# A sine-weighted attention block in fp32: one head per partition, four engine passes per sine, and half of the sums moved to TensorE

## Chip, cores and metric

One Trainium2 chip, all 8 of its cores, each with 8 of the 64 images. The metric is the device time of the slowest core in microseconds, as the median of several executions.

## What is computed

Each image is cut in 36 patches of 768 numbers (tokens). Everything is float32.

```python
h = patches @ W_proj.T + b_proj + pos_emb              # 36 x 256 per image
x = layernorm(h)
q, k, v = x @ Wq.T + bq, x @ Wk.T + bk, x @ Wv.T + bv  # 16 heads of 16
sim = q @ k.T / sqrt(16) / (abs(temperature) + 0.1)
scores = sum(alpha[h, f] * sin(2*pi*sim / freq[f] + phi[h, f]) for f in range(5))   # freq 31, 37, 41, 43, 47
w = sigmoid(scores);  w = w / (w.sum(-1) + 1e-10)
h = h + layernorm((w @ v) @ Wo.T + bo) * gamma + beta
x = layernorm(h)
y = gelu(butterfly(x @ W_exp + b_exp) + up_bias)       # 1024 wide, ten 2x2 stages with weights
h = h + butterfly(y) @ W_con + b_con + down_bias       # ten more stages
```

[...]

## The kernel before

A core has 288 tokens, in three tiles of 96 (`TT`). The butterflies are folded into the weights while attention runs: GpSimd and VectorE grow the factors (`grow`), an engine places them as 32x32 blocks on diagonals of 128x128 matrices (`place_matrices`, `diag`), TensorE multiplies (`fold_up_low`, `fold_down_high`, then after a trip through DRAM `fold_up_high`, `fold_down_low`).

Tokens: `tokens` multiplies patches with `w_tok`; VectorE adds a row `pos` which GpSimd has made of the position table and the bias (L748), then statistics, GpSimd's inverse root (L752), `normed`. `ln_turn` transposes, `project` makes q and k.

Scores: heads stand in two groups (`HG`) of eight. `scores(hg)` keeps 32 keys of an image (`MAINK`) on 32 partitions with two heads beside each other along the columns (`qm`, L372), and the four remaining keys of all eight heads in one further tile (L381). So a row of scores `s` is 648 columns wide, and a column range stands for another head than the next: alpha and phi differ in three parts (`UPARTS`).

The chain: ten steps (`CHAIN`), a step for each frequency and group. A step is made of `arguments` on ScalarE (first 288 columns) and `other_arguments` on GpSimd (288 and 72, L791), `round_argument` on GpSimd (L799, adds 12582912.0), `fraction` on VectorE (L916), `sine` on ScalarE (L638), and `accumulate` on VectorE (three parts, L929 and L931). After five steps `sigmoid`.

Values: `main_values` and `rest_values` on TensorE, then copies by ScalarE, VectorE and GpSimd (`spread_v`, `spread_vr`) put v in block form with a column of ones, so that `values` (L417, L422) gives numerator and denominator at once, tokens on partitions. `divide` has reciprocals of 16 numbers a partition; `turn_out` transposes back; `out_proj`.

The rest: a layernorm of the result, the residual, another layernorm, then for eight blocks m `hidden(m)` (L499), `gelu(m)`, `contract(m)` (L506), and the result is added and stored. `keep_clock` issues products whose result is not used.

The order on each engine is written out by hand, each engine has a program of its own, and they meet at semaphores. Six PSUM banks turn in the order of `turn_order` (`open_turn` waits until the bank's former contents are drained); two are held. All loads are issued from SyncE.

## Time and profile before

| | us |
|---|---|
| median of 3 runs | 115.56 (115.31 to 116.47) |
| span of the profiled execution, core 2 (the page's core) | 123.5 |
| span of the profiled execution, core 3 | 112.0 |
| medians of the two dies | 112.1 and 115.6 |

The page describes the slowest core of one execution. That execution has spans, not a time of its own like the runs. Engine names in the rows: PE is TensorE, PEld its weight loads, DVE VectorE, ACT ScalarE, POOL GpSimd. A float32 matmul shows as two MATMUL and two LDWEIGHTS instructions; so x64 in a row is 32 matmuls. An x2 in a timeline row joins neighbours of different size where both come from one line, and "mean ns" is of one instruction.

### The profile page before, as it was taken

The page shows a single profiled execution, that of the slowest core. Times are in us where ns is not written, and L with a number is a line of the kernel's source. Part 1 is how long each engine was busy: PE and PEld are TensorE (multiplying, and loading weights), DVE is VectorE, ACT ScalarE, POOL GpSimd, SP SyncE. Part 2 cuts the span into 40 slices and gives each one's busy share as a digit, 9 for nine tenths or more (in the row PEclk, how much of TensorE's full clock was granted, in tenths as well). Part 3 has the DMA queues.
Part 4 walks back from the last instruction along what each step waited for, and adds up shares of the span by engine and source line. Part 5 has one row for each costly group of instructions (what it writes and reads, how often), then busy time and mean ns, then how long its engine had stood idle before and what let it go on. Part 6 is the DMA issues. An engine that isn't in the chain of part 4 may idle for free.

```text
span 123.5 us, 1989 instructions; the slowest of 8 cores (110.9 to 123.5 us)
## 1 busy us (share of the span) xinstructions
PE 98.0 (79%) x568; PEld 71.2 (58%) x568; DVE 53.9 (44%) x154; ACT 49.1 (40%) x98; POOL 47.1 (38%) x74
## 2 busy tenths in 40 slices
PE   2879169999840699980099999999799997999990
PEld 3756046866620588950055474555479796677770
DVE  5015174455099666899869330112129533000002
ACT  0000008688901977799997621010000240622210
POOL 7930441153894999999699000000002200000000
PEclk9999955999998559996555555555555569999999
DMA  3997999979926800945500000000000010000002
GB/s 24 256 231 144 288 325 362 229 128 307 167 61 168 173 0 0 223 122 142 197 3 0 0 0 0 0 0 0 0 5 0 1 1 0 0 0 8 0 0 96
DMA packets 6544, 11.30 MB, mean 92 GB/s; under 512 B 1669, under 2 KB 5030, under 8 KB 6022
## 3 DMA queue, kind: packets, MB, share of 16 engines
q1 hardware_dynamic: 6534, 11.18, 37.0%
q8 instruction: 5, 0.08, 0.3%
q14 instruction: 5, 0.04, 0.1%
HBM read 8.78 MB, written 2.40 MB: 91 GB/s over the span
## 4 chain that ended last, share of the span: by engine, by line
PE 46%; DMA 15%; SPq 9%; issue 9%; DVE 9%; ACT 5%; POOL 4%; DVEq 0%; POOLq 0%; ACTq 0%
DMA f_down_low<-in_down_low 15%; SPq L275 9%; PE bank L417 8%; PE bank L422 8%; PE bank L499 6%; PE bank L506 6%; PE bank L492 6%; PE bank L446 5%; DVE acc L931 3%; PE bank L485 3%; PE bank L332 2%; PE bank L458 2%; ACT v_main L597 2%; POOL n L799 2%; DVE diag_up_high L849 1%
## 5 line engine op out<-in xcount | busy, mean ns | idle before, releaser
L791 POOL TENSOR_SCALAR u<-s,inv_freq,turns 128x288 f32<-128x288 f32 (+1 forms) x20 | 17.9, 904 | 1.5 <-DVE n L916 1.5
L417 PE MATMUL bank<-v_main,acc 128*36 128x68 f32 x64 | 10.7, 323 | 6.7 <-ACT v_main L597 6.7
L341 PE MATMUL bank<-w_tok,xT 128*96 128x256 f32 x36 | 11.0, 469 | 5.4 <-DMA xT<-in_x 5.2
L417 PEld LDWEIGHTS bank<-v_main,acc 128*36 128x36 f32 x64 | 6.7, 166 | 13.2 <-issue 13.2
L757 POOL TENSOR_TENSOR rstd<-var,half_pow 96x3 f32<-96x3 f32 x2 | 1.7, 862 | 28.8 <-DVE var L873 28.8
L931 DVE SCALAR_TENSOR_TENSOR acc<-n,small,acc 128x288 f32<-128x288 f32 (+1 forms) x24 | 11.7, 541 | 0.8 <-ACT n L638 0.6
L341 PEld LDWEIGHTS bank<-w_tok,xT 128*96 128x96 f32 x36 | 6.9, 201 | 8.9 <-issue 6.3
L470 PE MATMUL bank<-w_con,diag_down_high 128*128 128x256 f32 x16 | 6.3, 562 | 5.8 <-ACT s L597 5.8
L422 PE MATMUL bank<-v_rest,acc 32*36 32x136 f32 x32 | 10.6, 433 | 0.0
L638 ACT ACTIVATE n<-n 128x648 f32<-128x648 f32 x10 | 7.5, 747 | 7.7 <-DVE n L916 7.7
L916 DVE SCALAR_TENSOR_TENSOR n<-n,u 128x648 f32<-128x648 f32 x10 | 8.4, 844 | 4.3 <-POOL n L799 4.2
L499 PE MATMUL bank<-xnT,w_up 128*128 128x288 f32 x32 | 8.8, 408 | 0.9 <-DVE xnT L849 0.9
L506 PE MATMUL bank<-gT,w_down 128*128 128x288 f32 x32 | 8.8, 408 | 0.1
L470 PEld LDWEIGHTS bank<-w_con,diag_down_high 128*128 128x128 f32 x16 | 4.5, 297 | 7.2 <-issue 6.2
L799 POOL TENSOR_SCALAR n<-u 128x648 f32<-128x648 f32 x10 | 7.5, 752 | 2.9 <-DVE acc L931 1.1
L597 ACT ACT_TABLE_LOAD x1 | 1.3, 1283 | 18.3 <-DVE grown_up_low L902 18.3
L458 PE MATMUL bank<-diag_down_low 128*128 128x128 f32 x40 | 6.6, 336 | 2.2 <-POOL diag_down_low L802 2.2
L1112 DVE TENSOR_TENSOR u<-bank,hT 128x288 f32<-128x288 f32 x2 | 0.9, 458 | 16.0 <-PE bank L506 15.9
L458 PEld LDWEIGHTS bank<-diag_down_low 128*128 128x128 f32 x40 | 6.4, 253 | 2.1 <-issue 2.1
L492 PE MATMUL bank<-w_con,diag_down_low 128*128 128x256 f32 x16 | 7.5, 653 | 0.0
L499 PEld LDWEIGHTS bank<-xnT,w_up 128*128 128x128 f32 x32 | 6.0, 190 | 2.6 <-issue 1.1
L506 PEld LDWEIGHTS bank<-gT,w_down 128*128 128x128 f32 x32 | 6.0, 190 | 2.1 <-issue 0.5
(110 smaller groups left out, 167.8 us busy)
## 6 DMA issues: line engine op xcount, KB each, us to landing
w_exp<-in_w_exp SPq DMA_DIRECT2D x1, 1028.0 KB, 15.1
up_scratch<-half_up SPq DMA_DIRECT2D x1, 1028.0 KB, 9.9
w_exp<-up_scratch SPq DMA_DIRECT2D x4, 257.0 KB, 4.7
w_attn<-in_w_attn SPq DMA_DIRECT2D x2, 512.0 KB, 17.1
w_con<-in_w_con SPq DMA_DIRECT2D x1, 1024.0 KB, 15.3
down_scratch<-half_down SPq DMA_DIRECT2D x4, 256.0 KB, 4.0
w_con<-down_scratch SPq DMA_DIRECT2D x1, 1024.0 KB, 5.5
xT<-in_x SPq DMA_DIRECT2D x3, 288.0 KB, 6.9
```

Source lines behind the costliest of these rows:

```text
L275: sp.dma_start(dst, src).then_inc(loaded[name], 16)
L341: ins = pe.matmul(b[0:TT, 0:E], xT[:, tt, k, :], w_tok[:, k, :], start=(k == 0), stop=(k == KC - 1))
L417: pe.matmul(out, acc[:, hg, par * MAIN + img * TOK:par * MAIN + (img + 1) * TOK], v_main[:, img, 2 * hg + par, :].rearrange("p (h w) -> p ...
L422: ins = pe.matmul(b[rows, c0:c0 + HPG * VW], acc[band, hg, q0:q0 + TOK], v_rest[band, quad, hg].rearrange("p h w -> p (h w)"), start=False ...
L458: pe.matmul(held[1][:, E:E + P], matrix("down_low", 0), matrix("down_low", 1), start=True, stop=True)
L470: ins = pe.matmul(b[:, j * E:(j + 1) * E], matrix("down_high", 2 * c + j), w_con[:, 2 * c + j, :], start=True, stop=True)
L492: ins = pe.matmul(b[:, j * E:(j + 1) * E], matrix("down_low", 2 * c + j), w_con[:, 2 * c + j, :], start=True, stop=True)
L499: ins = pe.matmul(b[:, 0:TOKENS], w_up[:, k, m * P:(m + 1) * P], xnT1[:, k, :], start=(k == 0), stop=(k == EC - 1))
L506: ins = pe.matmul(held[ek][:, 0:TOKENS], w_down[:, m, ek * P:(ek + 1) * P], gT[:, m, :], start=(m == 0), stop=(m == NB - 1))
L791: pool.tensor_scalar(u[:, c % 2, columns], s[:, hg, columns], inv_freq[:, f:f + 1], turns[:, at:at + 1], ALU.mult, ALU.add).then_inc(u_oth ...
L799: pool.tensor_scalar(n[:, c % NBUF, :], u[:, c % 2, :], 1.0, ROUND, ALU.mult, ALU.add).then_inc(rounded, 1)
L931: ins = dve.scalar_tensor_tensor(out=dst, in0=src, scalar=al, in1=dst, op0=ALU.mult, op1=ALU.add)
```

## The change

- Tiles are 108, 108 and 72 tokens (three, three and two images). Position and bias enter as one more matmul of 37 rows (`early`), and the statistics read PSUM. The patches and `small` move up among the loads, and ScalarE issues three of them.
- Scores: partition = head (two heads in each band of 32 partitions, 16 keys each); `scores(hg)` is 32x32 tiles only. So one phi and one alpha per partition serve all 648 columns. The temperature goes into q.
- A step of the chain is: `round_argument` on GpSimd, from `s` straight to an integer tile; `fraction` on VectorE; `sine` on ScalarE, with phi as its bias; and `accumulate` on VectorE in the first five steps. In the last five, `feed_sum` on TensorE multiplies with diagonal matrices of alpha (`alphas`) and adds in PSUM.
- Values: computed in 32x64 pieces for every band (`value_rows`), drained by four instructions (`drain_v`). `weigh` has 96 matmuls of 32x32 tiles for the numerators, transposed already, and six wide ones with `same` for the denominators; `divide` is elementwise on 128x288, and there is no `turn_out`.
- GpSimd does all growths and places a matrix set by one instruction (`place_matrices`). The up_high and down_low sets come after the chain.
- TensorE: `fold_up_low` moves behind `scores(0)`, `fold_up_high` and all of `fold_down_low` behind `out_proj`. Banks are assigned by a table (`TURNS`). The second `keep_clock` is gone.

```diff
+TURNS += [(("fold", 1, c), (3, 2, 4, 3)[c], 1) for c in range(4)]
+TURNS += [(("acc", h), h, 0) for h in range(HALVES_I)]
...
+            def feed_sum(f):
+
+                pe.wait_ge(sin_ready, NF + f + 1)
+                for half in range(HALVES_I):
+                    out = open_turn(pe, "acc", half) if f == 0 else banks[turn[("acc", half)][0]]
+                    ins = pe.matmul(out[:, 0:HCOLS], alphas[:, f, :],
+                                    g[:, (NF + f) % NBUF, half * HCOLS:(half + 1) * HCOLS],
+                                    start=(f == 0), stop=(f == NF - 1))
...
+            def weigh(hg):
+
+                pe.wait_ge(weights_ready, hg + 1)
+                out = open_turn(pe, "num", hg)
+                for img in range(IMGS):
+                    half, slot = divmod(img, SLOTS)
+                    for c in range(CHUNKS):
+                        for b in range(BANDS):
+                            pe.matmul(out[band(b), image(img)], v_blk[band(b), img * CHUNKS + c, hg, :],
+                                      acc[band(b), hg, main_cols(img, c)], start=(c == 0), stop=False,
+                                      skip_group_check=True)
...
             for c in range(CHAIN):
-                sine(c)
-                if c + 2 < CHAIN:
-                    arguments(c + 2)
-                if c == 0:
-                    drain_scores(1)
...
+                if c < 4:
+                    for blk in range(2 * c, 2 * c + 2):
+                        drain_up_low(blk)
+                sine(c)
+                if c == 3:
+                    drain_scores(1, 0)
+                if c in (6, 7):
+                    for j in range(2):
+                        drain_down_high(2 * (c - 6) + j)
...
+                pool.tensor_scalar(n[:, c % NBUF, :], s[:, hg, :], 1.0 / FREQS[f], turns[:, c:c + 1],
+                                   ALU.mult, ALU.add).then_inc(rounded, 1)
...
+                done = c - NBUF + 1
+                if 0 < done <= NF:
+                    dve.wait_ge(acc_done, done)
+                elif done > NF:
+                    dve.wait_ge(acc_fed, done - NF)
+                dve.scalar_tensor_tensor(out=g[:, c % NBUF, :], in0=s[:, hg, :], scalar=1.0 / FREQS[f],
+                                         in1=n[:, c % NBUF, :], op0=ALU.mult, op1=ALU.subtract).then_inc(frac_ready, 1)
...
+                drain(dve.tensor_scalar(den[:, hg, :], b[:, 0:TOKENS], 1e-10, None, ALU.add), "den", hg)
+                wait_drained(dve, "den", hg)
+                dve.reciprocal(rden[:, hg, :], den[:, hg, :]).then_inc(rden_ready, 1)
```

On TensorE, between the second group's scores and the hidden layer, there stood before (diag sets, `w_con` and `w_exp` are the folds; `v_main`, `v_rest` and `acc` the value products, whose pairs of rows repeat eight times for each group):

```order
L381 MATMUL bank<-qT,k_rest 32x36 x8
L470 MATMUL bank<-w_con,diag_down_high 128x256 x8
L393 MATMUL bank<-w_attn,x_main 128x256 x4
L403 MATMUL bank<-w_attn,x_rest 128x256 x4
L478 MATMUL bank<-diag_up_high,w_exp 128x128 x16
L440 MATMUL bank<-row_bo,ones_row 96x256 x3
L417 MATMUL bank<-v_main,acc 36x4x17 x2
L422 MATMUL bank<-v_rest,acc 36x136
```

and now from the second group's scores on (`x_keys` are the keys of the values, `g` the sines, `v_blk` and `v_rest` the values, `small` and `same_slot` the masks of the denominators):

```order
L414 MATMUL psum<-qT,k_rest 32x36 x16
L431 MATMUL psum<-w_attn,x_keys 32x64 x128
L440 MATMUL psum<-w_attn,x_keys 32x64 x16
L526 MATMUL psum<-w_con,diag_down_high 128x256 x8
L450 MATMUL psum<-g,alphas 128x324 x10
L466 MATMUL psum<-acc,v_blk 32x36 x8
L470 MATMUL psum<-acc,v_rest 32x36 x4
```

The up_high fold left the place ahead of the value products; it now stands behind the output projection with the other two:

```order
L502 MATMUL psum<-w_attn,oT 108x256 x2
L502 MATMUL psum<-w_attn,oT 72x256
L534 MATMUL psum<-diag_up_high,w_exp 128x128 x16
L541 MATMUL psum<-w_exp,diag_up_high 128x1 x8
L548 MATMUL psum<-w_con,diag_down_low 128x256 x8
```

On GpSimd, from the first roundings to the end of the chain, three rows a step stood ten times before (`u` the arguments, `n` the rounded ones, `v_rest` values in block form):

```order
L768 TENSOR_TENSOR grown_down_low<-f_down_low,grown_down_low 128x256
L791 TENSOR_SCALAR u<-s,inv_freq,turns 128x288
L791 TENSOR_SCALAR u<-s,inv_freq,turns 128x72
L799 TENSOR_SCALAR n<-u 128x648
L778 TENSOR_TENSOR v_rest<-vr,small 128x8x16 x2
```

and now one row a step, with the growth and placement of one set between the groups:

```order
L829 TENSOR_SCALAR n<-s,turns 128x648 x5
L798 TENSOR_SCALAR grown_down_high<-f_down_high 128x16
L801 TENSOR_TENSOR grown_down_high<-f_down_high,grown_down_high 128x32
L801 TENSOR_TENSOR grown_down_high<-f_down_high,grown_down_high 128x64
L801 TENSOR_TENSOR grown_down_high<-f_down_high,grown_down_high 128x128
L801 TENSOR_TENSOR grown_down_high<-f_down_high,grown_down_high 128x256
L808 TENSOR_TENSOR diag_down_high<-grown_down_high,small 128x1024
L829 TENSOR_SCALAR n<-s,turns 128x648 x5
```

The argument pairs are gone from GpSimd, and six instructions have come between its fifth and sixth rounding.

## Rows read from the trace of the kernel before

**Rows 1.** Cores: span and granted clock; last, the page's clock line (core 2).
```profile
core 2: 123.5 us, clock 0.765
core 3: 112.0 us, clock 0.862
...
PEclk9999955999998559996555555555555569999999
```

**Rows 2.** Core 3, stages: span, busy time by engine, clock, DMA; last, TensorE alone.
```profile
33.10:53.70 20.60, 13.68 (x70) 11.27 (x68) 16.74 (x34) 12.55 (x29) 17.73 (x23) 0.83 0.46 106
53.70:69.80 16.10, 9.51 (x48) 4.89 (x48) 11.95 (x24) 14.03 (x20) 11.34 (x14) 0.50 0.22 67
69.80:93.00 23.20, 21.20 (x137) 15.52 (x136) 10.82 (x39) 3.87 (x8) 1.72 (x2) 0.91 0.03 1
93.00:112.00 19.00, 16.00 (x64) 12.00 (x64) 0.92 (x2) 5.07 (x9) 0.00 (x0) 0.99 0.05 17
...
60.20:69.80 9.60, 9.51 (x48) 0.50 0.01 3
```

**Rows 3.** Core 3, timeline of the start: start, length, instruction, wait ahead of it.
```profile
8.94 0.15 DVE L1027 TENSOR_SCALAR inv_temp<-small 128x1 f32<-128x1 f32 x1 [6.00 <-DMA small<-in_small]
...
10.26 0.43 PE L341 MATMUL bank<-w_tok,xT 128*96 128x256 f32 x1 [0.28 <-DMA xT<-in_x]
...
14.29 0.42 DVE L857 TENSOR_TENSOR h<-bank,pos 96x256 f32<-96x256 f32 x1 [2.51 <-POOL pos L748]
...
22.66 0.41 DVE L881 TENSOR_SCALAR xn<-h,mv,rstd 96x256 f32<-96x256 f32 x1 [0.80 <-POOL rstd L752]
```

**Rows 4.** Core 3, timeline of the chain: its start, then one step.
```profile
33.15 1.02 POOL L791 TENSOR_SCALAR u<-s,inv_freq,turns 128x288 f32<-128x288 f32 x2
...
43.22 0.73 POOL L799 TENSOR_SCALAR n<-u 128x648 f32<-128x648 f32 x1 [0.22 <-DVE acc L931]
43.93 2.11 POOL L791 TENSOR_SCALAR u<-s,inv_freq,turns 128x288 f32<-128x288 f32 x2
...
44.06 0.84 DVE L916 SCALAR_TENSOR_TENSOR n<-n,u 128x648 f32<-128x648 f32 x1 [0.97 <-POOL n L799]
44.81 1.32 DVE L931 SCALAR_TENSOR_TENSOR acc<-n,small,acc 128x288 f32<-128x288 f32 x3
44.99 0.74 ACT L638 ACTIVATE n<-n 128x648 f32<-128x648 f32 x1 [0.81 <-DVE n L916]
...
46.26 0.73 POOL L799 TENSOR_SCALAR n<-u 128x648 f32<-128x648 f32 x1 [0.22 <-DVE acc L931]
```

**Rows 5.** Small matmuls, timeline: two rows of core 3, one of core 4.
```profile
31.18 1.20 PE L372 MATMUL bank<-qm,kT 32*32 32x72 f32 x64 [0.61 <-ACT s L597]
32.31 0.35 PE L381 MATMUL bank<-qT,k_rest 128*32 128x36 f32 x16
...
33.17 1.47 PE L372 MATMUL bank<-qm,kT 32*32 32x72 f32 x41 [1.60 <-issue]
```

**Rows 6.** Core 3, groups by line: busy time and mean ns, idle before.
```profile
L642 ACT ACT_TABLE_LOAD x2 | 2.6, 1283 | 1.7 <-DVE acc L931 1.7
...
L986 DVE RECIPROCAL rden<-den 100x16 f32<-100x16 f32 x4 | 0.9, 252 | 0.2
L768 POOL TENSOR_TENSOR grown_up_high<-f_up_high,grown_up_high 128x256 f32<-128x256 f32 x1 | 0.7, 722 | 0.0
L768 POOL TENSOR_TENSOR grown_up_high<-f_up_high,grown_up_high 128x128 f32<-128x128 f32 x1 | 0.5, 453 | 0.0
L1033 DVE RECIPROCAL inv_temp<-inv_temp 128x1 f32<-128x1 f32 x1 | 0.2, 164 | 0.1
```

**Rows 7.** Wide matmuls: one group, three timeline rows of core 3, core 2's chain.
```profile
L478 PE MATMUL bank<-diag_up_high,w_exp 128*128 128x128 f32 x32 | 3.7, 275 | 0.0
...
82.63 1.51 PE L446 MATMUL bank<-w_attn,oT 128*96 128x256 f32 x6 [0.71 <-DVE oT L849]
83.81 1.09 DVE L1006 BATCH_NORM_STATS2 stats<-bank 96x6 f32<-96x256 f32 x3 [1.33 <-PE bank L446]
85.67 1.97 PE L492 MATMUL bank<-w_con,diag_down_low 128*128 128x256 f32 x8
...
109.00 0.97 PE bank L499 x4
```

More of the change, by code:

```diff
@@ new lines, with turn_table @@
+TURNS += [(("ub",), 2, 1)]
+TURNS += [(("down", c), (7, 0, 1, 5)[c], 1) for c in range(4)]
+TURNS += [(("hT", 0), 6, 1), (("hT", 1), 2, 1)]
+TURNS += [(("lnT", 1, 0), 7, 1), (("lnT", 1, 1), 0, 1), (("lnT", 1, 2), 1, 1)]
+TURNS += [(("m1", m), (5, 6, 2, 7, 0, 1)[m % 6], 1) for m in range(NB)]
+TURNS += [(("y", 0), 3, 1), (("y", 1), 4, 1)]
+def turn_table():
+    table, fills, drains = {}, [0] * 8, [0] * 8
+    for name, bank, parts in TURNS:
+        table[name] = (bank, drains[bank], fills[bank] + 1, drains[bank] + parts)
+        fills[bank] += 1
+        drains[bank] += parts
+    return table
@@ L740, in _ @@
                 drain_residual(ek)
+            for tt in range(NT):
+                drain_ln(1, tt)
             act.wait_ge(hid_ready, 1)
@@ L1064, in _ @@
[L1064 to L1069 removed]
+                    dve.wait_ge(loaded["small"], 16)
+                    temperature()
+                if tt == 1:
+                    constants()
+                token_normed(tt)
+            for hg in range(HG):
+                drain_k(hg)
+            drain_scores(0, 1)
             fraction(0)
[L1071 removed]
@@ L1102, in _ @@
-            variances(2)
-            for tt in range(NT):
-                normed(2, tt)
-            for tt in range(NT):
-                drain_ln(tt)
+                if c < NF:
+                    accumulate(c)
+            drain_v()
+            for hg in range(HG):
+                divide(hg)
+            dve.wait_ge(loaded["gamma"], 16)
+            stat(1, 0)
+            stat(1, 1)
+            mean(1, 0)
+            variance(1, 0)
+            stat(1, 2)
+            mean(1, 1)
+            variance(1, 1)
```

1082 lines of the change are left out of this document (517 added, 565 removed).

## Prediction

> **What bounds the kernel now.** I read the spans of the cores first. Core 3 shows 112.0 us, while core 2, which the page describes, shows 123.5: its granted TensorE clock is at half (0.5 of full speed, 1.2 GHz) from about slice 19 to 31 of 40 [rows 1]. So the sum below is made on core 3. Its 112.0 and the median of the runs, 115.56, leave 3.6 us; the profile gives no time of its own for that execution, so 3.6 is taken as what lies around a span.
>
> Next I cut core 3 by stage [rows 2]. Up to 69.8 the sine chain holds GpSimd, VectorE and ScalarE, and TensorE is granted 0.50. From 69.8 TensorE is the bound: 21.2 of 23.2 us busy up to 93.0 and 16.0 of 19.0 after it.
>
> One pass of the chain shows why it is long [rows 4]. GpSimd's rounding (L799) of one pass and the next start 3.04 us apart (43.22 and 46.26). A pass costs GpSimd an argument pair (L791) and a rounding (0.73), VectorE a fraction (L916, 0.84) and three accumulations (L931, 1.32 together), ScalarE an argument and a sine (L638, 0.74). The L791 pair takes 1.02 us at 33.15, when VectorE has nothing with two tensor operands, and 2.11 at 43.93, beside L916 and L931: GpSimd beside such an instruction takes about double.
>
> Ahead of that, GpSimd's sum of position and bias keeps VectorE from the first tile until 14.29, though all of x0 and x1 had come by 10.26; the third tile is normalized at 22.66 [rows 3].
>
> **Start of the program.** Position and bias become a matmul, so that wait goes, and `small` is late next. Before, it was the fourth load: by the shapes 1167 KB, all in by 8.9; x1 made it 1456 KB by 10.26 [rows 3], so 288 KB take 1.3 us. Now `small` is the seventh, 1868 KB over two queues: 12.1. GpSimd waits for it and makes alphas (640 elements) and four masks ahead of the first inverse root. Its two-operand instruction costs 0.45 at 128 and 0.72 at 256 elements [rows 6], 2.1 ns for each more: 1.5 for alphas, 1.8 for the masks. First inverse root 16.2, first tile normalized 16.7, the others 2.8 (constants stand between) and 2.3 later: 21.8, against 23.1. TensorE idles from 13 to 17, so I charge the projections half clock: 8 x 0.485 (two rows of four instructions in 0.97 [rows 7]) is 3.9 at full, 7.8 at half, and about 6.5 of it stand ahead of scores. The k copies are longer (four each on two engines). scores(0) starts at 28.9, as before (29.1).
>
> **Price of a small matmul.** 32 matmuls of 72 columns took 1.20 us (37 ns each), 8 of 36 columns 0.35 (44 ns, ends included) [rows 5]. Half the columns of the first gives 19 as lower end, 44 is the upper; I take 27 ns. So scores(hg), now 96, costs 2.6 us, the 144 value matmuls 3.9, the 96 of weigh(hg) 2.6. If the four bands of value matmuls did not run beside each other, each would cost 64/288 of 0.485, 108 ns: 15.5 us, the upper end of that term. At half clock an instruction of the first kind took 36 ns instead of 19 [rows 5].
>
> The Trainium skill, page "TensorE: Matmul & The Clock Gate", section "Wait — 56ns, not 53.3ns?", says that two matmuls never start closer than about 25 ns, however small. This trace has 64 in 1.20 us, 19 ns apart, in 32x32 tiles, so the rule does not hold for them here. By the rule a float32 matmul (two instructions) would cost 50 ns and the sum be about 10 us more, 116.
>
> **The chain.** The scores leave PSUM in two copies; first rounding at 32.0 (first argument at 33.15 before). A pass is now four instructions: rounding from s to an integer, fraction, sine, and in the first group an accumulation. The rounding: 0.73 without pointer scalars, and 360 elements in two pieces with them 1.02 [rows 4]; I take 0.95 alone and 1.8 beside VectorE. Ends: 0.73 and 1.5 alone, since no row has an integer output. VectorE: 0.84 + 0.84. A pass is 1.8, with the start-up the fifth rounding ends at 38.6. Then GpSimd grows down_high (16 to 256 elements: 0.22, 0.25, 0.32, 0.45, 0.72, in all 2.0) and places it in one instruction of 1024 elements, 2.3 (ends 1.4, at the 1.4 ns per element of the rounding with pointers, and 4.6 beside VectorE). Partly beside VectorE: 5.1, to 43.7. fraction(5) is queued ahead of accumulate(4) on VectorE, so that waits too, and ScalarE's sine behind it. Passes 5 to 9 have no accumulation: 1.25 each, last rounding 49.9, last sine 51.6 if nothing else holds.
>
> TensorE does hold. fold_down_high(3) reuses the bank of (0), which ScalarE empties only after the seventh sine, at 48.9, and feed_sum(0) is queued behind. A feed is 2 x 324 columns: 1.1. Fractions 8 and 9 wait for feeds 0 and 1. At full clock the last sine ends at 53.5, at half at 56; I take 54.5, and feeds done at 56.0. ScalarE's table load (1.28 [rows 6]) and sigmoid (0.74) overlap VectorE's four value drains (1.9) and GpSimd's v_rest (1.3): weigh(0) at 57.0.
>
> **Values to the output projection.** Before, the first half of the value products held TensorE from 60.2 to 69.8 at half clock [rows 2], and four flips stood in the way. Now weigh is 2.6 and the denominators 2 x 288 and 4 x 72 columns, 1.45: 4.1. With the bias row 1.3 and weigh(1) 4.1, gaps 0.5: 67.0. divide(1) is on the path: sum 0.5, reciprocal of 288, product 0.5. The reciprocal of 16 elements took 0.252, of one 0.164 [rows 6]: 5.9 ns each, 1.85 (lower end 0.5, like another pass over 288). 3.2, to 70.2; out_proj(1) 1.5 [rows 7]: 71.7.
>
> **The tail.** fold_up_high (3.7, L478), the bias fold (half its instructions, 1.9) and four down folds (twice L492's 1.97, less one end: 3.5) [rows 7] all stand behind out_proj(1): 9.1, to 80.8. They hide VectorE's two normalizations, which took 83.81 [rows 7] to some 92 and now run from 71 to 81. GpSimd's two growths and placements (8.6 from 57, beside the divisions more) end by 68. Then flips, transposes and drains, 2.3: first hidden matmul at 83.2, before 93.0. From there nothing changes: 19.0 [rows 2]. The gelu table load goes, but it lay beside matmuls: nothing.
>
> Sum: 32.0 to the first rounding, 22.5 to the last sine, 2.5 to weigh, 10.0 to its end, 3.2, 1.5, 9.1, 2.3, 19.0: 102.1 us, with 3.6 around it 105.7: **106 us**, 8% under 115.56.
>
> **Rivals.**
> A. The forecast, 0.60. For it: on core 3 half clock ended with the stage of 128x128 folds [rows 2], and feeds and folds are of that kind. Own range 101 to 111.
> B. Slower: TensorE loses its clock in the gaps around fold_down_high and does not get it back before the folds end, as core 2 had 0.5 for 13 slices [rows 1]; from 60.2 to 69.8 value products did not bring it back. Price, the full-clock cost once more: feeds 2.2, denominators 2.9, bias 1.3, projection 3.0, folds 9.1, flips 1.5, together 20: 126. It decides once more than 10 of the 20 are lost. Against it: folds stand 9 us without a break. 0.11.
> C. Small matmuls bound by issue, all at the 44 ns of the 0.35 us row: scores(0) +1.6, scores(1) and values +4.1 of which 2 show, weigh +3.3: 113. Against it: the 37 ns for twice the columns. 0.08.
> D. GpSimd's rounding at 1.5 alone, 3.0 beside VectorE: first group +6, second +3, less 2 hidden behind feeds: 113. 0.11.
> E. Full clock all along: projections 3 earlier, last sine 1.5 earlier: 101. 0.10.
> That the chain doesn't shrink is not left open: 20 L791 and 10 ScalarE arguments are gone.
>
> **Numbers.** 106 us; 99 to 116 takes in A, C, D, E and B's milder half. A measurement of this kernel tells about 1%. Faster by over 1%: A, C, D, E less 0.05 for C and D at their upper ends, 0.84. Within 1%: those 0.05 and 0.02 of B, 0.07. Slower: 0.09.
>
> **What would show it.** Roundings 1.8 apart from 32, a hole of 5 us, then 1.25 apart; last sine near 54; each weigh near 4.1; reciprocals of 1.85; TensorE without a break from 71.7; first hidden matmul at 83. The forecast is wrong if roundings stand over 2.5 apart (D), small matmuls take 44 ns (C), value rows over 6 us, or PEclk is 0.50 from 57 to 80 (B).

## The result and the profile after

The changed kernel is slower: 129.15 us median of 4 runs (128.30 to 130.37) against 116.02 for the kernel before, ratio 1.113 (95% interval 1.102 to 1.125). On a second chip it took 127.06 us, ratio 1.078 (1.072 to 1.085). The forecast was 106, range 99 to 116. A die that falls to a lower clock makes some executions some per cent longer; ratios, here and below, are made of the others, and where a run had too few of those beside it, no ratio stands.

I begin again with the spans of the cores, here three of the changed kernel, the longest and the shortest among them (core, span, mean granted clock); the other five lie between 120.1 and 124.4.

```profile
core 4: 128.3 us, clock 0.827
core 5: 119.7 us, clock 0.900
core 6: 128.8 us, clock 0.868
```

Before, core 3 took 112.0 [rows 1]. Now the best of eight takes 119.7, and they spread over 9 us. The profiled execution took 130.37 us, so 1.6 lie around its longest span, not the 3.6 of the forecast. I read core 5, the shortest: what is late even there is late everywhere. These are rows of its chain that ended last, in order of time (start, us, what; "issue" is time in which the engine waited for nothing that the profile shows).

```profile
1.50 10.32 DMA early<-in_early
11.96 1.16 PE psum L368 x2
...
35.15 0.81 POOL n L829
...
43.24 0.53 issue
...
44.68 1.63 PE psum L431 x78
46.31 4.96 issue
51.27 3.64 PE psum L431 x128
54.91 0.36 issue
...
67.59 0.33 PE psum L466 x11
68.89 2.07 issue
72.14 2.20 PE psum L479 x4
74.34 0.84 PE psum L483 x8
75.18 1.47 PE psum L495 x6
78.24 2.76 issue
...
81.57 2.22 PE psum L479 x4
83.79 1.22 PE psum L483 x8
85.11 0.47 DVE den L999
...
101.12 3.15 PE psum L555 x12
```

First, the load `early`, issued at 1.50, takes 10.3 us to land, and TensorE's first real product starts at 11.96; before, its first products on tokens started at 6.20 (core 3). Second, TensorE stops five times for 0.4 to 5 us with nothing to wait for, each time inside a run of small matmuls: scores (L407), value_rows (L431) and weigh (L466). Third, the denominators (L479 and L483) take 3.0 and 3.4 us where 1.45 had been charged: they run close behind a stop, and the clock granted over them was 0.65 and 0.57. Groups of waits show the stops by line (engine and line waited at, releaser: us, times, longest), core 5; the third one of L431 is 0.30 us, ahead of its first product. The other seven cores stop at the same products, with 0.9 to 5.7 us each in scores, value_rows and weigh.

```profile
PE psum L431 <- issue: 5.6, 3, 5.0
PE psum L466 <- issue: 4.8, 2, 2.8
```

A stop is not seen only by TensorE. VectorE's ninth fraction waits 7.9 us for a diagonal product (L450) that stands behind value_rows and the fold in TensorE's queue, and ScalarE's last sine ends at 65.2 (core 5, VectorE, timeline). A fraction takes the whole turns, which the rounding found, off the argument of the sine.

```profile
62.34 0.83 DVE L965 SCALAR_TENSOR_TENSOR g<-s,n 128x648 f32<-128x648 f32 x1 [7.87 <-PE psum L450]
```

What brings the stops is in the lines of the DMA queues (packets, MB, share). First the kernel before, then the changed one; the line of PE counts TensorE's passes (PE) and weight loads (PEld).

```profile
PE 98.0 (79%) x568; PEld 71.2 (58%) x568; DVE 53.9 (44%) x154; ACT 49.1 (40%) x98; POOL 47.1 (38%) x74
...
q8 instruction: 5, 0.08, 0.3%
```

```profile
PE 96.1 (75%) x1390; PEld 76.3 (59%) x1390; DVE 39.8 (31%) x90; ACT 37.2 (29%) x70; POOL 44.4 (34%) x70
...
q8 instruction: 11, 0.18, 0.6%
```

A packet of q8 is 16 KB. A float32 matmul is recorded as two passes, each with its weight load; the change takes the passes from 568 to 1390, and the packets from 5 to 11. With 256 instructions (128 passes and their loads) to a packet these counts give 4.4 and 10.9, so q8 is TensorE's, and the run of L431 between two stops, 128 passes, is one packet. On core 5 packets leave at about 41.3, 48.6, 52.8, 68.5 and 78.5 us, and TensorE resumes 2.4 to 2.7 us behind each, at 43.77, 51.27, 55.27, 70.96 and 81.00: from packet to resumption the time hardly changes, and a stop is long when its packet leaves late. The longest stop falls where the store of the half fold fills the DMA engines: the queue lines of core 5 for 42.3 to 48.5 us hold no instruction packet, those for 48.5 to 50.0 hold one, and TensorE resumes at 51.27.

```profile
q1 hardware_dynamic: 1016, 1.04, 100.0%
...
q8 instruction: 1, 0.02, 5.8%
```

The stages of core 5 (window, length, busy time and instructions of PE, PEld, DVE, ACT, POOL, granted clock, DMA share, GB/s) show what else a stop costs: behind the long one the clock was granted at 0.50 (1.2 GHz), and 128 passes of L431 took 3.64 us. On core 3, behind a stop of 2.3 us, the same 128 took 1.99 (the last line, of core 3's timeline).

```profile
48.00:52.00 4.00, 0.73 (x28) 0.73 (x32) 2.29 (x2) 0.79 (x1) 3.62 (x5) 0.79 0.12 19
52.00:57.00 5.00, 4.64 (x180) 4.40 (x173) 2.48 (x3) 0.88 (x2) 3.06 (x2) 0.50 0.93 214
```

```profile
52.41 1.99 PE L431 MATMUL psum<-w_attn,x_keys 128*32 128x64 f32 x128 [2.32 <-issue]
```

The loads in the second window fill the DMA engines too (0.93), and yet the packet of 52.8 us left in it and cost a stop of 0.36 only, so not every transfer holds a packet up.

The tail went as foreseen: `L555` starts its hidden products at 101.12, 16.0 us behind the last denominator, and the rest takes 18.6.

### The profile page after: what moved, and what is told of

It reads as the page before. It is cut to its first block, busy times and chain, and to the rows that moved or that the text cites. A ratio compares the mean times of both kernels' runs of the same rounds, so it can differ in the third digit from the quotient of the medians.

```text
span 128.8 us, 3467 instructions; the slowest of 8 cores (119.7 to 128.8 us)
## 1 busy us (share of the span) xinstructions
PE 96.1 (75%) x1390; PEld 76.3 (59%) x1390; DVE 39.8 (31%) x90; ACT 37.2 (29%) x70; POOL 44.4 (34%) x70
## 4 chain that ended last, share of the span: by engine, by line
PE 63%; issue 16%; DMA 7%; DVE 5%; ACT 4%; POOL 2%; ACTq 0%; DVEq 0%; POOLq 0%
PE psum L375 8%; DMA early<-in_early 7%; PE psum L555 6%; PE psum L563 6%; PE psum L431 5%; PE psum L526 4%; PE psum L479 3%; PE psum L466 3%; PE psum L534 3%; PE psum L392 3%; PE psum L548 3%; PE psum L483 3%; PE psum L407 2%; PE psum L495 2%; PE psum L502 2%
## 5 line engine op out<-in xcount | busy, mean ns | idle before, releaser
L965 DVE SCALAR_TENSOR_TENSOR g<-s,n 128x648 f32<-128x648 f32 x10 | 9.3, 938 | 17.7 <-PE psum L450 11.6
L829 POOL TENSOR_SCALAR n<-s,turns 128x648 int32<-128x648 f32 x10 | 13.3, 1332 | 3.4 <-DVE s L893 2.5
L431 PE MATMUL psum<-w_attn,x_keys 128*32 128x64 f32 x256 | 6.9, 293 | 8.2 <-issue 8.2
L695 ACT ACTIVATE g<-g,angle 128x648 f32<-128x648 f32 x10 | 8.4, 835 | 12.0 <-DVE g L965 12.0
L431 PEld LDWEIGHTS psum<-w_attn,x_keys 128*32 128x32 f32 x256 | 6.2, 159 | 8.8 <-issue 8.8
L375 PE MATMUL psum<-w_tok,xT 128*108 128x256 f32 (+1 forms) x36 | 11.1, 472 | 0.0
L466 PE MATMUL psum<-acc,v_blk 32*32 32x36 f32 x256 | 5.7, 231 | 6.0 <-issue 5.0
L555 PE MATMUL psum<-xnT,w_up 128*128 128x288 f32 x32 | 8.8, 408 | 1.4 <-ACT xnT L649 1.4
L466 PEld LDWEIGHTS psum<-acc,v_blk 32*32 32x32 f32 x256 | 5.1, 137 | 7.5 <-issue 7.5
L375 PEld LDWEIGHTS psum<-w_tok,xT 128*108 128x108 f32 (+1 forms) x36 | 7.1, 205 | 3.8 <-issue 1.4
L563 PE MATMUL psum<-gT,w_down 128*128 128x288 f32 x32 | 8.7, 406 | 0.0
L555 PEld LDWEIGHTS psum<-xnT,w_up 128*128 128x128 f32 x32 | 6.0, 190 | 3.1 <-issue 1.5
L563 PEld LDWEIGHTS psum<-gT,w_down 128*128 128x128 f32 x32 | 6.1, 190 | 1.7
```

The costliest lines, as they stand in the source:

```text
L375: ins = pe.matmul(b[rows_of(tt), 0:E], x[:, k, :], w_tok[:, k, :], start=False, stop=(k == KC - 1))
L431: ins = pe.matmul(outs[img // SLOTS][band(b), at:at + 64], x, w_attn[:, 2, k, 64 * b:64 * b + 64], start=(k == 0), stop=(k == EC - 1), ski ...
L466: pe.matmul(out[band(b), image(img)], v_blk[band(b), img * CHUNKS + c, hg, :], acc[band(b), hg, main_cols(img, c)], start=(c == 0), stop=F ...
L555: ins = pe.matmul(b[:, 0:TOKENS], w_up[:, k, m * P:(m + 1) * P], xnT1[:, k, :], start=(k == 0), stop=(k == EC - 1))
L563: ins = pe.matmul(b[:, 0:TOKENS], w_down[:, m, ek * P:(ek + 1) * P], gT[:, m, :], start=(m == 0), stop=(m == NB - 1))
L695: act.activation(g[:, c % NBUF, :], g[:, c % NBUF, :], ACT.Sin, bias=angle[:, c:c + 1], scale=SIN_SCALE).then_inc(sin_ready, 1)
```

## The experiments

My theory: TensorE runs out of instructions. They come in 16 KB packets, a run of tiny matmuls uses one up faster than the next comes, and it comes later still beside a large transfer. What stands around it (a late `early`, the diagonal products that tie the sines to TensorE, half clock behind each stop) adds to it. Rivals: the stops belong to the operations; TensorE's work alone is the bound; the diagonal products by themselves cost the time.

Time is the median of whole executions, and beside it stands the median span of one core over all executions of the kernel (8 cores each). Issue is the sum of TensorE's "issue" waits of the profiled run, mean of eight cores; last sine likewise, read from the timelines. e1 to e6 and e8 ran on the chip of c_after, e7 and e9 to e11 on another, e12 and e13 on a third, e14 on a fourth; across chips only the ratios are compared. The time of the kernel before is of the executions that ratios are made of, as medians of five groups of its runs.

| kernel | time, us | ratio to before (95%) | core span | issue | last sine |
|---|---|---|---|---|---|
| before | 115.4 to 115.9 | 1 | 112.8 to 113.0 | 0.5 | 66.4 |
| changed, first chip | 129.15 | 1.113 (1.102 to 1.125) | 123.9 | 13.0 | 68.7 |
| c_after, unedited | 127.06 | 1.078 (1.072 to 1.085) | 121.6 | 10.9 | 65.9 |
| e1_early_first | 125.70 | | 119.2 | 12.2 | 64.7 |
| e2_shift16 | 125.67 | | 120.8 | 12.6 | 66.2 |
| e3_store_later | 124.55 | | 120.5 | 10.4 | 61.4 |
| e4_no_feed | 125.63 | | 120.8 | 10.9 | 65.5 |
| e6_spread | 122.64 | 1.059 (1.052 to 1.066) | 117.5 | 7.3 | 62.2 |
| e7_early_spread | 119.13 | 1.033 (1.024 to 1.043) | 114.0 | 7.4 | 59.5 |
| e8_all | 119.11 | 1.025 (1.015 to 1.034) | 115.6 | 4.9 | 61.0 |
| e9_feed_kept | 119.43 | | 114.6 | 4.3 | 62.0 |
| e10_end_clock | 117.05 | 1.005 (0.998 to 1.012) | 113.6 | 5.2 | 62.1 |
| e13_bias_ahead (e10 again) | 118.15 | | 113.2 | 5.0 | 62.4 |
| e12_bias_inside | 117.33 | 1.011 (1.007 to 1.015) | 114.0 | 4.7 | 62.2 |
| e11_fold_between | 129.42 | 1.110 (1.075 to 1.145) | 122.2 | 6.3 | 61.1 |
| e14_drain_last | 115.97 | 1.000 (0.991 to 1.009) | 112.4 | 5.3 | 60.3 |

**c_after.** The control, not edited.

> The changed kernel, not edited, on the chip of the runs beside it, so that edits are compared on one chip. If chips are alike: time 128 to 130 us, median span of a core 123 to 125 us, TensorE 'issue' waits of 10 to 15 us a core. If chips differ (the four edited kernels stood at 124.6 to 125.7 us on theirs, whatever the edit): 125 to 127 us.

It took 127.06 us: the second case. So 125 to 126 us of an edited kernel is no gain by itself; edits are read by the place they should change.

**e1_early_first.**

```diff
-            load("tok_a", w_tok[:, 0:KC // 2, :], t["w_tok"][:, 0:KC // 2, :])
             load("early", early[:, :], t["early"])
+            load("tok_a", w_tok[:, 0:KC // 2, :], t["w_tok"][:, 0:KC // 2, :])
```

> ScalarE issues the loads `early` (the token bias, position table and scale the first TensorE products wait for) ahead of the first half of the token weights. Theory (the start is late because `early` lands at 11.8 us, 3.1 us after the token weights): the first token product moves from 11.96 us to about 9 to 9.5, the first layer-normed rows, the scores and the first rounding each follow by 2 to 3 us, and the whole kernel gains 2 to 3 us. Rival (a small transfer beside the loaded queues takes its 10 us wherever it stands, or the first half of the token weights now lands as late): first token product not before 11.5 us, time within 1 us of the changed kernel. Second rival (TensorE's clock is lower for the start it makes earlier, or an instruction refill falls in another place): start earlier by 2 us or more, but under 1 us of it left at the end.

The theory held at its place: the first token product moved to 8.61 (core 1's timeline), and the first rounding came at 33.1, mean of eight cores, in place of 35.9 in c_after. The time is 1.4 us under c_after's and the median core span 2.4, with issue waits of 12.2 us in place of 10.9. e7 tries the same edit on top of e6.

```profile
8.61 1.15 PE L368 MATMUL psum<-early 37*108 37x256 f32 x2 [3.00 <-DMA early<-in_early]
```

**e2_shift16.**

```diff
-            keep_clock(7, 10)
+            keep_clock(7, 26)
```

> Sixteen more idle products, some 16 to 64 more TensorE instructions, stand in TensorE's wait for `early`; nothing else changes. Theory (TensorE's 'issue' stalls of 2 to 5 us are refills of its instructions, one for each 16 KB block of the program that it has run through): every stall falls on an earlier matmul of the program, by as many matmuls as half of the instructions added: the long one in value_rows, which stands at a certain matmul of it, moves forward in the program by 8 to 32 matmuls, its length stays 4 to 6 us, the time stays within 2 us of the changed kernel. Rival (the stalls belong to the operation: a PSUM write, a tile-size switch, the store in DRAM): each stall stays at the same matmul of value_rows and of weigh.

The rows are value_rows on core 5: first of the changed kernel, then of e2.

```profile
44.68 1.63 PE L431 MATMUL psum<-w_attn,x_keys 128*32 128x64 f32 x79 [0.30 <-issue]
51.27 3.64 PE L431 MATMUL psum<-w_attn,x_keys 128*32 128x64 f32 x128 [4.96 <-issue]
```

```profile
42.54 1.50 PE L431 MATMUL psum<-w_attn,x_keys 128*32 128x64 f32 x47
46.38 3.64 PE L431 MATMUL psum<-w_attn,x_keys 128*32 128x64 f32 x128 [2.34 <-issue]
```

Sixteen idle products are 32 passes, and the stop came 32 passes earlier, 47 in place of 79; the distance of 128 stayed. The stop belongs to the count of instructions, not to the operation. Its length did not stay within the 4 to 6 us foreseen: on core 5 it was 2.3. There the packets of the store were through by about 44.5 us, not 48.5, and the instruction packet left at 43.7; that this made the stop short is my reading. The edit did one thing besides: on cores 1 and 5 the idle products reached almost up to the first token product, and the first twelve passes on `w_tok` took 2.84 us in place of the changed kernel's 4.2 and 4.4. This is the run that settled what a stop is.

**e3_store_later.**

```diff
             for blk in range(NB):
                 wait_drained(sp, "fold", 0, blk)
+            wait_filled(sp, "v", 2)
             sp.dma_start(up_dram...
```

> SyncE's store of the folded upper half (up_scratch<-half_up), which fills the DMA engines from 43.9 to 48.5 us in the changed kernel, waits in addition until TensorE has filled the last bank of value rows. Theory (the 5 us stall of TensorE in value_rows is an instruction refill that waits behind that store's packets): the stall there shrinks to 2 to 3 us on most cores, value_rows end 2 to 3 us earlier; the halves read back from the scratch come 5 to 10 us later, but are not waited for until the folds at the end, so the time falls by 1 to 3 us. Rival (the stall is not the store's): the stall stays 4 to 6 us and the time within 1 us; if the read back is waited for after all, the time rises.

Waits of core 0, c_after and then e3 (whose lines stand one lower: L432 is value_rows, L467 weigh).

```profile
PE psum L431 <- issue: 6.4, 2, 4.0
...
PE psum L466 <- issue: 4.5, 2, 2.3
```

```profile
PE psum L467 <- issue: 6.5, 2, 5.6
...
PE psum L432 <- issue: 1.8, 3, 1.1
```

The longest stop in value_rows shrank to 1.1 us (on the eight cores to 1.1 to 2.0, from 2.0 to 4.5 in c_after), and the last sine came 4.5 us earlier. But the chain of stores and loads that the edit delayed now lay beside weigh(0), and a stop of 5.6 us stood there (4.2 to 6.2 on the eight cores, where c_after had 2.1 to 3.2). The long stop goes where the transfers go: contention is shown, and the remedy was only half one.

**e4_no_feed.** The second group is accumulated by VectorE, `feed_sum` and its banks go.

```diff
-            for f in range(NF):
-                feed_sum(f)
...
-                if c < NF:
-                    accumulate(c)
+                accumulate(c)
```

> The second group of heads is accumulated by VectorE too, as the first is, in place of the diagonal products on TensorE: half of one part of the change undone, everything else left. Theory (a sine slot was free only once TensorE had done its product, and TensorE was late by its refills and value rows: VectorE's wait of 7.9 us at 62.3 us): that wait goes, VectorE does 5 more accumulations of 1.25 us, the last sine ends about 59 to 61 us in place of 65.2, the weigh(1) and all behind it moves only as far as TensorE (value rows to 57.4, fold 61.2, weigh(0)) lets it: 4 to 7 us off the time. Rival (TensorE is the bound on the whole stretch 43 to 85 us, the sines only waited with it): last sine earlier by 4 us or more, but the end of weigh(1) by under 2 us, time within 2 us. Second rival (accumulating on VectorE is what bounds the stretch, as the change supposes): time rises by 3 to 6 us.

None of the three came: time and last sine (65.5) equal those of c_after. The wait of 7.9 us went, and five accumulations of 0.9 to 1.4 us took its place; weigh(0) then waited for GpSimd's spread value rows, 6.8 us on core 0, behind VectorE's drain. So the diagonal products were neither a gain nor the cause of the loss here.

**e5_before_small.** The number of instructions by itself, in the kernel before. The products share a bank with an open output sum and change it, so the kernel's output is not the right one.

```diff
+            def small_run(products):
+                for i in range(products):
+                    rows = slice(32 * (i % 4), 32 * (i % 4) + 32)
+                    pe.matmul(held[1][rows, E:E + 36], ident[rows, 0:32], ident[rows, 0:36], start=True, stop=True,
+                              skip_group_check=True)
```

> The kernel before, with 128 idle 32x32 matmuls on 36 columns (512 TensorE instructions, the form of those of the change) put in at each of two places where its TensorE waits: behind the second scores (33.7 to 40 us) and behind the bias row (53 to 60 us). It leaves nothing out. Theory (instructions come in 16 KB blocks, each fetch takes some 2 to 3 us from request to resumption, and tiny matmuls eat a block in under 2 us): each run of 128 shows one or two 'issue' waits of 1 to 3 us, none of which the kernel before has, so a run takes 4 to 8 us in place of 128 x 19 ns = 2.4 us. Rival (the stalls belong to operations of the changed kernel only, not to the number of instructions): both runs go through in 2.4 to 3.5 us without an 'issue' wait of over 0.5 us.

Core 0, timeline of TensorE, both runs (L463).

```profile
34.66 0.65 PE L463 MATMUL bank<-small 32*32 32x36 f32 x50
35.62 0.40 PE L463 MATMUL bank<-small 32*32 32x36 f32 x20 [0.31 <-issue]
37.25 1.91 PE L463 MATMUL bank<-small 32*32 32x36 f32 x128 [1.23 <-issue]
42.08 1.11 PE L463 MATMUL bank<-small 32*32 32x36 f32 x58 [2.91 <-issue]
...
57.59 2.28 PE L463 MATMUL bank<-small 32*32 32x36 f32 x247
63.27 0.27 PE L463 MATMUL bank<-small 32*32 32x36 f32 x9 [3.40 <-issue]
```

The theory holds without any operation of the change: 128 passes between stops again, and 1.2 to 3.4 us for each; on core 1 4.4 and 5.0. The last run shows the other side: 247 passes went in 2.28 us, 9 ns each (18.5 a matmul), as long as instructions were there. The first run took 8.5 us (34.66 to 43.19), the second 5.95, where the price of a small matmul alone gives 2.4. The time rose from 115.4 to 118.8 us (one execution), although both runs stand where TensorE waits.

**e6_spread.** The half stores taken away from the runs of small matmuls.

```diff
             for blk in range(NB):
                 wait_drained(sp, "fold", 0, blk)
-            sp.dma_start(up_dram...half_up[:, :, :]).then_inc(up_stored, 16)
-            sp.wait_ge(up_stored, 16)
+                sp.dma_start(up_dram...[:, blk, :], half_up[:, blk, :]).then_inc(up_stored, 16)
+            sp.wait_ge(up_stored, 16 * NB)
+            wait_filled(sp, "v", 2)
...
             sp.wait_ge(down_stored, 16 * DIAG)
+            wait_filled(sp, "num", 1)
```

> The stores and loads of the half folds are moved away from TensorE's runs of small matmuls: the upper half is stored in eight pieces, each as soon as its block is drained (from about 37 us), read back only when TensorE has filled the last bank of value rows, and the lower half is read back only after the sums of weigh(1). Theory (a refill behind megabyte transfers takes 5 to 6 us, one beside quiet DMA about 2): the stalls in value_rows and in weigh fall to about 2 us each, 'issue' waits of a core go from 10 to 15 us to 6 to 9 us, time falls by 3 to 5 us against the unedited kernel of the same chip. Rival (the stores only meet the stalls by chance): sum of issue waits within 1.5 us of the unedited kernel's, time within 1 us. Danger: the lower half read back late makes the last folds wait (0 to 2 us).

Waits of core 0 (L434 is value_rows, L469 weigh):

```profile
PE psum L469 <- issue: 3.5, 2, 2.6
...
PE psum L410 <- issue: 1.9, 4, 0.9
...
PE psum L434 <- issue: 1.7, 2, 1.5
```

4.4 us off the time, 4.1 off the median core span and 3.6 off the issue waits, as expected; by the ratios (1.078 and 1.059) it is 2.2 us, under the expected 3 to 5.

**e7_early_spread.** e6 with e1's edit.

```diff
             load("early", early[:, :], t["early"])
+            load("tok_a", w_tok[:, 0:KC // 2, :], t["w_tok"][:, 0:KC // 2, :])
```

> `early` loaded first on top of the spread stores, and nothing else. Theory (both are losses of their own, one at the start, one in the refills): 2 to 3 us below the spread stores alone (122.6 us), so 119.5 to 121 us, first rounding at 33 to 34 us in place of 36. Rival (the start is won back or lost by the sine chain or the clock): within 1 us of 122.6.

By the ratios (1.059 and 1.033) 2.9 us under e6, within the expected 2 to 3; the first rounding came at 32.9 in place of 36.0, the last sine 2.7 earlier. The late load is a loss of its own.

**e8_all.** e7 with e4, and with the fold of the upper high half ahead of weigh(0).

```diff
-            spread_v_rest()
             for h in ("up_high", "down_low"):
...
+                if h == "up_high":
+                    spread_v_rest()
...
+            pe.wait_ge(loaded["up_back"], 16 * DIAG)
+            pe.wait_ge(diag_ready["up_high"], 1)
+            for ek in range(EC):
+                for c in range(2):
+                    fold_up_high(ek, c)
             pe.wait_ge(v_drained, HG * PAR)
             pe.wait_ge(v_rest_ready, 1)
             weigh(0)
```

> All remedies together: `early` loaded first, the spread stores, the second group accumulated by VectorE, and the upper high half placed by GpSimd ahead of the spread value rows and folded by TensorE ahead of weigh(0), in the wait for the sines, with the value rows drained by VectorE after the eighth accumulation. Theory: early 3 to 4 us, stores 3 to 4 us, the fold taken off the end 3.6 us, no wait of a sine for TensorE 1 to 3 us: 10 to 13 us below the unedited kernel of the same chip, near 114 to 118 us, level with the kernel before. Rival (TensorE's refills and low clock bound everything, so that remedies share one gain): 5 to 8 us below. In neither case is it faster than the kernel before by over 2%: some 7 to 9 us of refills are left.

8.0 us under c_after, 6.2 by the ratios: the rival's 5 to 8. Its ratio can't be told from that of e7, which has neither of its two further edits. Ahead of weigh(0) the fold now waited 4.5 us for its read back on core 0 and 3.8 for GpSimd's matrices on core 3. At the end, from out_proj(1) to the first hidden product, core 3 took 11.7 us in place of e7's 12.7, though a fold of 3.7 us had left: it had been hidden work in the wait for the layer norms. And the first twelve hidden passes took 4.6 us there in place of 3.2.

**e9_feed_kept.** e8 with the diagonal products kept; the fold stands behind them. Against e8:

```diff
+            for f in range(NF):
+                feed_sum(f)
...
-                accumulate(c)
+                if c < NF:
+                    accumulate(c)
                 if c == 7:
                     drain_v()
```

> As the kernel with all remedies, but the second group is accumulated by the diagonal products on TensorE, as the change has it, and the upper high half is folded behind them. It tells what that part of the change is worth when TensorE is not held up by refills behind the stores. Theory (the products were late only through TensorE's stalls; by themselves they save VectorE 1.25 us a frequency): last sine 1 to 2 us earlier than the 61 us of the kernel with all remedies, time 1 to 3 us under its 119.1 us. Rival (the coupling itself costs): last sine at 62 us or later, time 119 to 122 us.

The theory failed, and the rival's numbers came: last sine 62.0, time 119.4. Part of that was my own: as in e8, VectorE's four value drains (1.8 us) stood ahead of its last fraction (e14 takes this up).

**e10_end_clock.**

```diff
                 turn_residual(ek)
+            keep_clock(3, 12)
             for tt in range(NT):
                 ln_turn(1, tt)
```

> As the one before it, with twelve idle 128x128 products ahead of the last flips, as the kernel before the change has them. Theory (TensorE idles behind the layer norms from 89 to 94 us and its first hidden products then run at half clock, 4.58 us in place of 3.15): the first twelve hidden products fall to 3.2 to 3.6 us, time 1 to 1.5 us lower. Rival (twelve products end before the clock is decided, or push the flips back): within 0.5 us.

Core 3: of e9, then of e10.

```profile
92.26 5.37 PE L558 MATMUL psum<-xnT,w_up 128*128 128x288 f32 x12 [0.64 <-ACT xnT L652]
```

```profile
87.94 2.89 PE L517 MATMUL psum<-idle 128*128 128x128 f32 x24
...
92.14 3.15 PE L558 MATMUL psum<-xnT,w_up 128*128 128x288 f32 x12 [0.81 <-ACT xnT L653]
```

2.2 us there, and 2.4 us off the time (1.0 off the median core span): with the idle products the granted clock stayed at 1.00 on core 3 (2.4 GHz), where e9 had 0.57 over its first hidden products. The changed kernel itself didn't need them, for its folds filled that gap.

**e11_fold_between.** e10 with the last fold moved.

```diff
             out_bias_row()
+            pe.wait_ge(loaded["down_back"], 16)
+            pe.wait_ge(diag_ready["down_low"], 1)
+            for c in range(4):
+                fold_down_low(c)
             weigh(1)
```

> As the one before it, with the fold of the lower low half (16 products, 3.7 us at full clock, 32 TensorE instructions per product pass) between weigh(0) and weigh(1) in place of behind the output projection, and the lower half read back at once. Theory (a refill is hidden where few instructions take long): the 'issue' wait of weigh(1), 2 us, goes to under 0.5 us; as the fold leaves the wait for the layer norms at the end, where it cost nothing, the time stays within 1.5 us. Rival (a refill costs its 2 us wherever its block begins): the wait stays at 1.5 us or more, time 2 to 4 us up.

12.4 us slower than e10, far outside both. Core 1 of e11, TensorE, timeline:

```profile
79.69 0.19 PE L472 MATMUL psum<-acc,v_rest 32*32 32x36 f32 x1 [1.20 <-issue]
...
93.19 1.19 PE L364 MATMUL psum<-small,h 108*128 108x108 f32 x6 [4.06 <-DVE h L1026]
94.18 5.26 PE L516 MATMUL psum<-idle 128*128 128x128 f32 x24
```

The stop in weigh(1) stayed at 1.20. The fold had covered TensorE's wait for the layer norms; without it TensorE stood still for 4.1 us, the clock was granted at 0.51 behind it, the twelve idle products took 5.26 us in place of 2.89, and the flips stood behind them. Against core 1 of e10, out_proj(1), with the fold of 3.7 us now ahead of it, started 3.8 us later (85.94), the hidden products 6.7 later (100.75), and from 105 us on the hidden layer ran at 0.83 of the clock, 2.3 us longer. And the read back, no longer delayed, met weigh(0): on core 5 a stop of 4.7 us stood there, with its packet issued at 70.3 only.

**e12_bias_inside and e13_bias_ahead.** Six wide products of 1.5 us inside the block of small ones, or ahead of it.

```diff
+                    if hg == 1 and img == 3:
+                        out_bias_row()
                 close_turn(ins, "num", hg)
...
             weigh(0)
-            out_bias_row()
             weigh(1)
```

> As the kernel with end clock, feed kept, spread stores and `early` first, with the bias row's six wide products (1.5 us) issued inside weigh(1), behind its fourth image, in place of ahead of it. Theory (TensorE asks for the next block of 128 matmul passes on entering the one before, so that only work that stands inside the block of small passes can hide the fetch; the fold ahead of weigh(1) stood outside it): the 'issue' wait of weigh(1), 1.2 to 1.8 us, goes to 0 to 0.3 us, first reading of the second denominators 1.2 us earlier, time 1 to 1.5 us lower than the same kernel with the row ahead, run beside it. Rival (a block border costs its 1.2 us however long the block took, as it did with the fold ahead): the wait stays at 1 us or more and the time within 0.4 us.

> The same kernel with the bias row ahead of weigh(1), run again beside the other on one chip, as its partner: 116.5 to 117.5 us, 'issue' wait in weigh(1) 1.2 to 1.8 us on most cores, and 0 to 1% over the kernel before.

Core 1, the row behind the stop in weigh(1), of e12 and of e13:

```profile
74.19 0.23 PE L473 MATMUL psum<-acc,v_rest 32*32 32x36 f32 x4 [0.87 <-issue]
```

```profile
75.24 0.23 PE L473 MATMUL psum<-acc,v_rest 32*32 32x36 f32 x4 [1.19 <-issue]
```

At this place the wait was 0.9 to 2.1 us on the eight cores of e13 and 0 to 0.9 in e12, but on four cores of e12 a second stop of 0.3 to 0.7 stood ahead of the row. Cores 2 and 6 gained nothing in sum (1.6 and 0.9 us, against 1.5 and 0.9), and the time shows no gain (117.33 and 118.15, core spans 114.0 and 113.2). In e13 on this core the packet went out at 72.9 and TensorE resumed at 75.2, 2.4 us later; in e12 at 71.4 and 74.2, 2.8. So there is no fixed price to a border, and work inside the block hides some of it; not the whole 1.5 us, and why is open.

**e14_drain_last.** e10 with the value drains behind the last fraction again.

```diff
-                if c == 7:
-                    drain_v()
+            drain_v()
...
+                    if ek == EC - 1 and c == 1:
+                        pe.wait_ge(v_drained, HG * PAR)
                     fold_up_high(ek, c)
```

> As the kernel with `early` first, spread stores, the fold of the upper high half ahead of weigh(0) and the end clock, but VectorE drains the value rows behind its last fraction again, not ahead of it (that had put 1.8 us on the sine chain: last sine 62 us with the order changed, 59.5 us without), and only the last quarter of the fold waits for the drain. Theory (the order was right, the place of the drain was the loss): last sine 59 to 60 us, weigh(0) at 64 to 65 us in place of 67, time 1.5 to 2.5 us under its 117.0 us, so 114.5 to 115.5 us: 0 to 1.5% faster than the kernel before. Rival (weigh(0) waits for the fold and for GpSimd's spread value rows instead): last sine earlier by 2 us, weigh(0) by under 1 us, time within 0.5 us of 117.

115.97 us, ratio 1.000 (0.991 to 1.009). Last sine 60.3, weigh(0) at 65.5 in place of 67.1, mean of eight cores: between the two expectations, since the last diagonal product and the fold now stood ahead of it. The interval overlaps that of e10 (1.005), so a gain of this edit in time is not shown. The best form of the change that I found equals the kernel before; none is shown to beat it.

## Why the prediction was wrong

On core 5 the sum can be laid beside its steps; the terms between the marks are what counts.

| step | forecast | core 5 |
|---|---|---|
| first rounding | 32.0 | 35.2 |
| to the last sine | 22.5 | 30.0 |
| to weigh(0) | 2.5 | 2.4 |
| two weighs and the bias row | 10.0 | 17.4 |
| divide and out_proj(1) | 4.7 | 4.9 |
| folds | 9.1 | 8.8 |
| to the hidden products, and tail | 21.3 | 21.0 |
| span | 102.1 | 119.7 |

Three steps failed and carry nearly the whole of these 17.6 us.

- **"Price of a small matmul".** While instructions last, the 27 ns taken were about right: without their stops the two weighs took 2.5 and 2.2 us (2.6 charged), a matmul of e5 18.5 ns, one of the value rows 31 at full clock (64 columns; 1.99 us for 64). What was missing is that it was priced as if instructions were always there. The sum has 2.6 us for each scores, 3.9 for the value rows and 2.6 for each weigh; on core 5 the stops add 5.9 us in the first stretch (0.5, 5.0 and 0.4, all in its chain that ended last) and 4.8 in the second. e2, e3, e5 and e6 show this. The forecast's own sign "value rows over 6 us" came: they took 7.5 us without their stops and 12.8 with them.
- **The clock.** Rival B feared a low clock from 57 to the end of the folds. It came in shorter pieces, mostly behind stops: value rows at 28 ns a pass (3.64 us for 128), and denominators at 6.5 us where 2.9 were charged. Not all of that is clock, for on core 1 of e10 a set of them took 2.0 us at a granted clock of 1.00: 1.1 us is a price set too low, 2.5 the clock. With the stops it makes the 7.4 of the second stretch (4.8 and 3.6, less 1 where small terms were cheaper). The folds behind them ran at full clock, as the forecast had it against B.
- **"Start of the program".** I charged the late `small`, which landed at 11.5, near the 12.1 taken, and not `early`. It is 53 KB on ScalarE's queue and landed at 11.8. The forecast let TensorE begin when x0 and the token weights were in, 3.1 us before that; e7 against e6 puts it at 2.9 in the time.

The sine chain was mis-sized with two signs: a rounding took 1.53 us in steady state against 1.8, growth and placement 5.75 against 5.1. The last fractions then waited for TensorE, a wait foreseen in kind ("fractions 8 and 9 wait for feeds 0 and 1") at 1.5 to 4 us and measured at 7.9. What stood on time and in order: the reciprocal (1.95 against 1.85), the folds, the tail.

Rival D (roundings of 1.5 alone, 3.0 beside VectorE) did not come. Rival C comes nearest in kind, small matmuls bound by their instructions, but as a steady 44 ns and 7 us in all, not as stops. Slower than before had a chance of 0.09. The range was too narrow for the same reason: it held errors of price, not a resource that was never used up before. Its sign stood in the rows, however: [rows 5] have `33.17 1.47 PE L372 ... [1.60 <-issue]` from core 4, one refill that came too late in the kernel before, in a run of small matmuls. I used the row for its length and didn't ask what the wait in its bracket was, nor what 2.4 times as many instructions would make of it.

On this point the Trainium skill, page "Runtime: NRT & Kernel Launch", section "Instruction fetch mechanics", has instructions refilled in 16 KiB blocks of 256 through the sequencer's own DMA queue, and the cost of a border "mostly hidden". The size agrees with the trace (16 KB packets, 128 passes with their loads between stops). The hiding does not in runs of small matmuls: there a border cost 0.3 to 6.2 us in the traces of the changed kernel and of its edits.

The time is 23.4 us over the forecast's 105.7. Core 5's span has 17.6 of them; the other 5.9 are the 9.5 from its span to the time, less the 3.6 charged. They come with the spread of the cores: 119.7 to 128.8 on one program. The stops alone don't explain it. Cores 4 and 6 had more of them than core 5 (15.2 and 14.7 us of issue waits against 10.9), but core 2 had 15.3 with a span of 123.9, and core 3 the fewest, 10.0, with 124.4. That the slowest of eight draws the worst of several waits and of the clock behind them is how I read it; no run isolates it.

What stays open: why wide products inside a block hide only part of the refill, what sets the 2.2 to 2.8 us from packet to resumption, and which transfers hold a packet up.

## What to carry to other kernels

Count TensorE's instructions before cutting its work into small tiles: a float32 matmul was four, and a refill brings 256, so 64 matmuls. In the value rows of the changed kernel and its edits, the time from one resumption to the next, 128 passes on, never fell under 3.45 us, and stood at that in some twenty blocks, whether the passes themselves took 1.99 us or 2.96. So I estimate that in a longer run a matmul that takes under some 54 ns (3.45 us for 64) is bound by its instructions and not by its columns. A short run can escape this: in e5, behind wide products, 247 passes went through before the first stop. Look for waits named "issue" in the profile of before, and for the instruction queue's packets; one such wait in a run of small matmuls is the warning. Keep large transfers out of the stretches in which an engine runs fast through instructions, and when a reordering takes cover work out of a gap, count the clock that the gap costs as well.

## What the runs showed of the hardware

- From an instruction packet to TensorE's resumption 2.4 to 2.7 us passed in the five stops of core 5, and between two resumptions in the value rows never under 3.45 us.
- Beside a store that filled the DMA engines TensorE stood 5.0 us without instructions: the packet went out only at 48.6 us, when the store's had gone (e3 and e6 move and shrink this stop).
- Tiny 32x32 matmuls ran at 9.2 ns a pass (247 in 2.28 us in e5).
- A load of 53 KB took 10.3 us to land as the second on ScalarE's queue, beside a loaded SyncE queue; issued first, it let the first product of core 1 start at 8.61 us instead of 11.66 (e1).
- A gap of 4 us in TensorE's work was followed by a granted clock of 0.51, and 24 idle passes took 5.26 us in place of 2.89 (e11, e10).
